# A six-layer decoder on one core: the first layer of the next four elements beside the other five of this four

## The chip, the core and the metric

The kernel runs on one core of a Trainium2 chip. The metric is the device time of one execution in microseconds, from the runs of the unprofiled program; one more execution was profiled. The core has TensorE (matmuls, PE in the rows; its weight loads are PEld), VectorE (DVE), ScalarE (ACT), GpSimd (POOL) and SyncE (SP, which here issues every DMA). Each engine works through its own instructions in order, and they wait for each other by semaphores.

## The reference, cut to what matters

A batch of 64 elements, each 128 tokens by 128 channels, passes six layers, each followed by a residual and a layer norm:

```
x = ln(x + mamba(x))                 # L0_attn, called the mixer
x = ln(x + cross_attention(x, ctx))  # 16 heads, 120 context tokens, mask
x = ln(x + experts(x))               # 8 experts, the best 2 weighted
x = ln(x + self_attention(x))        # 16 heads, causal mask after the softmax
x = ln(x + layer(x, ctx))            # own values, 8-head cross attention, feed-forward
x = ln(x + cells(x))                 # six chained 8-head attentions
```

The mixer projects x to 4352 channels, convolves each over time with 4 taps, applies a silu, and then computes for each of 32 heads the causal product of C and B (64 states each), weighted by `exp` of sums of the step sizes, with its 8 channels of x. The result is gated with `silu(z)` and projected back to 128 channels. Everything is float32.

## The kernel before

All weights are loaded once and stay in SBUF. A trip handles four elements, called slots; 16 trips make the batch. The loop body is the same instructions 16 times. Each element has its own part of `big`, 32 tiles of 128 by 128: a mixer keeps its convolved channels there (tiles 0 to 31), and the later layers keep their activations, scores and expert results in the same tiles. So a slot's later layers can start only when its own mixer is done.

`chain()` lists an element's items in order: the mixer's (`dt`, `z`, nine `conv` jobs of up to four tiles, nine `conv_silu`, `cum`, `turn_xs`, four `ssd` and four `ssd_out`, `gated`, `turn_y`, `mixer_out`), then those of the decoder layers (`qkv`, `blocks`, `scores`, `turn_p`, `pv`, `turn_o`, `project` for each of nine attentions, `experts_up`, `experts_down` and so on). `schedule()` is a planner that runs when the kernel is built: with a nominal duration for each item and engine (`engine_times`) it places the items of the four slots one at a time, and each engine's instructions are then written out in the order of the planned starts (`engine_order`). Its weights are `MIXER_LEAD`, `LEAD`, `NEAR` and the table `URGENCY`.

The engines share the work of a convolution job this way: TensorE projects into a PSUM bank; ScalarE copies four tiles with the last tap and bias (line 976); VectorE adds the other three taps in twelve instructions (line 1220); ScalarE takes a tanh (line 987); GpSimd makes the silu of it in two multiplies of 128 by 512 (lines 1136 and 1137). An `ssd` item makes the decays on TensorE, their exp on ScalarE, and the product with C·B on VectorE (line 1247); an `ssd_out` item accumulates in PSUM (`acc<-xs_N,ring_l`). The gating multiply is line 1258. In the attentions VectorE takes the maximum of the scores and subtracts it (lines 1310 and 1302), and residuals get their bias row in line 1197. Almost all matmuls carry line 692, that of a helper.

TensorE opens each trip with nine matmuls into an unused bank (`WARM_UP`). SyncE loads the residual `x_N` at the trip's start (line 656), the next trip's `x_in_T` when all four mixers are done, the next context when the last cross attention has read it, and stores the output (line 648). It then waits for the store's landing and for all engines (`engines_done`), clears the trip's semaphores and lets the engines go. In the mixers, PSUM `acc[0]` and the `ring_l` buffers are shared by the slots, so their `ssd` items run in the order of the slots.

## Time and profile before

| | |
|---|---|
| median of 3 runs | 10072.23 us (10063.7 to 10092.67) |
| profiled execution | 10072.06 us, span 10069.9 us |
| TensorE matmuls busy | 7757.0 us, 77% |
| VectorE busy | 6391.6 us, 63% |
| ScalarE busy | 4612.8 us, 46% |
| GpSimd busy | 3481.6 us, 35% |
[...]

The span runs from the first to the last instruction. Busy time is the union of an engine's instructions. [...] A float32 matmul stands in the trace as two records, so a trip's 1957 matmuls are 3261 records (a few may be missing).

### The profile page before, as it was taken

What the parts mean: (1) busy time and instruction counts of PE and PEld (TensorE: products, weight loads), DVE (VectorE), ACT (ScalarE), POOL (GpSimd) and SP (SyncE); (2) the same over time, 40 slices, a digit from 0 to 9 for tenths busy, and PEclk for the clock granted to TensorE, in tenths of its full rate; (3) what the DMA queues carried; (4) which work ended last, traced back from release to release, by engine and by line L of the source; (5) the groups of instructions that cost most, each with busy time, mean ns of one, the idle gap of its engine ahead of it and who ended that gap; (6) DMA issues with size and microseconds to landing.
All of it is one profiled execution on the core that took longest, in us unless ns stands there. A gap on an engine that the chain in (4) does not pass through costs nothing. (4 is left out here: it accounts for less than half of the span.)

```text
span 10069.9 us, 148672 instructions
## 1 busy us (share of the span) xinstructions
PE 7757.0 (77%) x52176; PEld 6432.2 (64%) x52176; DVE 6391.6 (63%) x17818; ACT 4612.8 (46%) x11152; POOL 3481.6 (35%) x4246
## 2 busy tenths in 40 slices
PE   6777877778777787777877778777787777877778
PEld 5666766667566675656666567665666656666566
DVE  6566576665766657666576665766657666575665
ACT  4354453534535345353453534535345353453534
POOL 4333243332433324333242332423324233242332
PEclk8788887888878887788877888778787788877878
DMA  1000000000000000000000000000000000000000
GB/s 49 3 3 2 2 3 3 3 2 2 3 3 3 2 2 4 2 3 2 2 4 2 3 2 2 4 2 3 2 3 3 2 3 2 3 3 2 3 1 2
DMA packets 20044, 39.02 MB, mean 4 GB/s; under 512 B 3512, under 2 KB 14144, under 8 KB 18496
## 3 DMA queue, kind: packets, MB, share of 16 engines
q1 hardware_dynamic: 19264, 28.84, 0.9%
q8 instruction: 462, 7.57, 0.3%
q14 instruction: 318, 2.61, 0.1%
HBM read 24.64 MB, written 4.19 MB: 3 GB/s over the span
## 5 line engine op out<-in xcount | busy, mean ns | idle before, releaser
L1220 DVE SCALAR_TENSOR_TENSOR big<-bank,cols,big 128x127 f32<-128x127 f32 (+2 forms) x6144 | 1605.0, 343 | 472.5 <-ACT big L976 469.6
L692 PEld LDWEIGHTS acc<-head_values,big 128*128 128x128 f32 (+1 forms) x11264 | 1508.3, 217 | 73.6 <-issue 70.3
L692 PE MATMUL acc<-head_values,big 128*128 128x64 f32 (+10 forms) x11264 | 1509.4, 295 | 13.2 <-ACT big L1041 5.5
L1136 POOL TENSOR_TENSOR tanh_v<-tanh_v,big 128x512 f32<-128x512 f32 x768 | 974.7, 1269 | 1411.2 <-ACT tanh_v L987 811.2
L1310 DVE TENSOR_REDUCE top_score<-bank 128x4 f32<-128x512 f32 (+1 forms) x1408 | 902.8, 675 | 715.4 <-PE bank L692 713.5
L1126 POOL TENSOR_TENSOR key_blocks<-big,shape_c 128x512 f32<-128x512 f32 (+1 forms) x576 | 589.3, 1029 | 2152.5 <-ACT head_values L1029 1690.9
L1036 ACT ACTIVATE big<-big 128x512 f32<-128x512 f32 (+1 forms) x1408 | 846.6, 622 | 703.5 <-DVE big L1302 693.3
L692 PE MATMUL bank<-x_in_T,in_w 128*128 128x128 f32 x4352 | 775.2, 338 | 293.8 <-DVE big L1220 227.6
L1137 POOL TENSOR_TENSOR big<-tanh_v,big 128x512 f32<-128x512 f32 x768 | 974.3, 1269 | 60.2
L692 PE MATMUL bank<-key_blocks,big 64*128 64x512 f32 (+3 forms) x2816 | 789.3, 801 | 183.1 <-DVE gate L1353 63.2
L692 PEld LDWEIGHTS bank<-x_in_T,in_w 128*128 128x128 f32 x4352 | 682.5, 241 | 387.6 <-DVE big L1220 269.8
L976 ACT ACTIVATE big<-bank,cols 128x128 f32<-128x128 f32 x2048 | 763.5, 472 | 353.0 <-PE bank L692 353.0
L1104 POOL TENSOR_SCALAR rstd<-mv 128x1 f32<-128x1 f32 x640 | 142.3, 222 | 2208.3 <-DVE mv L1185 2206.3
L1302 DVE TENSOR_TENSOR big<-bank,top_score 128x512 f32<-128x512 f32 (+1 forms) x1408 | 898.4, 672 | 0.0
L859 PE MATMUL bank<-shape_c,big 128*128 128x128 f32 (+1 forms) x5632 | 816.9, 297 | 32.9 <-DVE big L1366 20.0
L859 PEld LDWEIGHTS bank<-shape_c,big 128*128 128x128 f32 (+1 forms) x5632 | 708.1, 154 | 124.4 <-issue 63.5
L1041 ACT ACTIVATE big<-bank 128x512 f32<-128x512 f32 (+1 forms) x1152 | 619.0, 600 | 181.1 <-PE bank L859 181.0
L1053 ACT ACTIVATE big<-bank,cols 128x128 f32<-128x128 f32 x1024 | 291.7, 367 | 799.6 <-PE bank L692 799.3
L692 PE MATMUL bank<-big,up_w 128*128 128x128 f32 x4096 | 582.7, 305 | 28.8 <-DVE big L1366 28.8
L692 PEld LDWEIGHTS bank<-big,up_w 128*128 128x128 f32 x4096 | 562.4, 221 | 56.6 <-DVE big L1366 32.5
L1022 ACT ACTIVATE big<-bank,edge_bias,rows 128x128 f32<-128x128 f32 x1152 | 436.8, 459 | 348.0 <-PE bank L692 344.4
L987 ACT ACTIVATE tanh_v<-big 128x512 f32<-128x512 f32 x512 | 318.7, 631 | 502.0 <-DVE big L1220 484.6
(151 smaller groups left out, 13175.1 us busy)
## 6 DMA issues: line engine op xcount, KB each, us to landing
x_in_T<-in_x_T SPq DMA_DIRECT2D x16, 256.0 KB, 2.6
x_N<-in_x SPq DMA_DIRECT2D x16, 256.0 KB, 3.5
out_x<-y SPq DMA_DIRECT2D x16, 256.0 KB, 2.2
ctx_T<-in_ctx_T SPq DMA_DIRECT2D x16, 240.0 KB, 2.5
in_w<-in_w_in SPq DMA_DIRECT2D x1, 2320.0 KB
up_w<-in_up SPq DMA_DIRECT2D x1, 2048.0 KB
misc_w<-in_misc SPq DMA_DIRECT2D x1, 1476.0 KB
edge_w<-in_edge SPq DMA_DIRECT2D x1, 1280.0 KB
```

The lines of the kernel that those rows point to most:

```text
L692: return pe.matmul(o, lhsT, rhs, start=start, stop=stop, skip_group_check=True)
L859: ins = pe.transpose(b[0:a.keys, m * TOK:(m + 1) * TOK], probs(s, j)[:, m, 0:a.keys], ident)
L976: ins = act.activation(v[:, t, :], b[:, t * P:(t + 1) * P], ACT.Identity, scale=col("taps", TAPS * ch + TAPS - 1), bias=col("conv_b", ch))
L1022: ins = act.activation(edge_T(s, i), b[:, i * P:(i + 1) * P], ACT.Identity, scale=rows[:, o:o + 1], bias=edge_bias[:, c:c + 1])
L1036: act.activation(sc, sc, ACT.Exp, scale=what.scale).then_inc(exp_done[s], 1)
L1041: read_out(act.activation(probs(s, j)[0:what.keys], b[0:what.keys, :].rearrange("p (m t) -> p m t", m=4), ACT.Copy), job)
L1126: pool.tensor_tensor(key_blocks[:, o % 2, :, 0:a.keys], keys_T(s)[:, 0:a.keys].unsqueeze(1).to_broadcast(shape), const(f"quad{a.heads}").u ...
L1136: link(pool.tensor_tensor(th, th, u, ALU.mult))
L1137: pool.tensor_tensor(u, th, u, ALU.add).then_inc(silu_done, 1)
L1220: ins = dve.scalar_tensor_tensor(out=v[:, t, back:], in0=b[:, t * P:(t + 1) * P - back], scalar=col("taps", TAPS * ch + TAPS - 1 - back), ...
L1302: read_out(dve.tensor_tensor(probs(s, j)[:, :, 0:a.keys], banks[j], m.unsqueeze(2).to_broadcast([P, 4, a.keys]), ALU.subtract), (kind, n, ...
L1310: dve.tensor_reduce(top_score[:, s, 4 * j:4 * j + 4], banks[j], AX, ALU.max).then_inc(dve_step, 1)
```

## The change

The element's chain is split in two: `mixer_chain()` (the mixer and the norm `x1`) and `decoder_chain()` (all the rest). The program becomes three sections: FIRST holds the four mixers of trip 0, EVERY runs 15 times and holds the decoders of trip i beside the mixers of trip i+1, and LAST holds the decoders of the last trip. The planner makes an order for each. To let both halves live together:

- the convolved channels move out of `big` into one buffer `bc` of 32 tiles that the four slots share, so a slot's convolution job waits until the slot before has used the same tiles (in ScalarE's copy, for the `bc` products of that slot);
- `big` shrinks to 24 tiles a slot; queries, keys and probabilities of the first three attentions move to tiles 2, 3 and 8 on;
- residual, norm statistics and normalised x of the mixer get buffers of their own (`x_res`, `stats_m`, `x1_N`), and the gated result is turned into `z_silu`;
- an `ssd` step waits only for the two convolution jobs it reads, not for the last of all;
- the output store's landing is waited for by VectorE at the start of the next section with decoders, not by SyncE at the end of the trip.

Cut to its core:

```diff
-def chain():
+def mixer_chain():
+    yield ("dt", None, ())
+    yield ("z", None, (("dt", None),))
+    yield ("conv", 1, ())
+    yield ("conv", 5, ())
...
+    for t in range(M_STEPS):
+        yield ("conv", t + 6, ()) if t + 6 < CONV_JOBS else None
+        yield ("ssd", t, (("cum", None), ("conv_silu", t + 1), ("conv_silu", t + 5)))
+        yield ("ssd_out", t - 1, (("ssd", t - 1), ("turn_xs", None))) if t else None
...
+MIXER_FROM = (0.0, 102.7, 80.2, 289.5)
+DECODER_FROM = (104.9, 30.7, 0.0, 0.0)
+MIXER_AHEAD = (103.2, -48.0, -81.5, -437.7)
+DECODER_AHEAD = (-14.8, -8.4, -43.8, -94.2)
+NEAR = 0.49
...
+    def needs(part, s, kind, what, after):
+        for k, w in after:
+            yield (k, w, s)
+        if kind == "conv" and what and s:
+            yield ("ssd", (what - 1) % M_STEPS, s - 1)
+        if kind == "ssd" and (what or s):
+            yield ("ssd", what - 1, s) if what else ("ssd", M_STEPS - 1, s - 1)
+        if kind == "ssd" and what < 2 and s:
+            yield ("ssd_out", what + M_STEPS - 2, s - 1)
+        if kind == "ssd_out" and what == 0 and s:
+            yield ("gated", None, s - 1)
+        if kind == "norm" and what == "x1" and "decoder" in parts:
+            yield ("project", CROSS0, s)
...
+FIRST, EVERY, LAST = Section("mixer"), Section("mixer", "decoder"), Section("decoder")
...
-        big = sb("big", [P, SLOTS, 32, P])
+        big = sb("big", [P, SLOTS, TILES, P])
+        bc = sb("bc", [P, M_BC_TILES, P])
...
                     if c == 0:
                         act.wait_ge(z_ready[s], 1)
+                    elif s:
+                        for odd in range(2):
+                            arrived(act, ("bc", (c - 1) % M_STEPS, s - 1, odd))
...
-                    if t == 0:
-                        pe.wait_ge(silu_done, SILU[("conv_silu", CONV_JOBS - 1, s)] + 1)
+                    pe.wait_ge(silu_done, max(part.silu[("conv_silu", t + 1 + i, s)] for i in (0, M_STEPS)) + 1)
...
+            def store(i):
+                for s in slots:
+                    sync.wait_ge(x_norm[s], LN["x6"] + 1)
+                sync.nop().then_inc(stored, -16)
+                sync.dma_start(out[i], y[:]).then_inc(stored, 16)
+
+            def end_section():
+                sync.wait_ge(engines_done, 4)
+                sync.sem_clear(trip_sems)
+                if "mixer" in now[0].parts:
+                    sync.nop().then_inc(res_loaded, -16)
+                for name in go:
+                    sync.sem_inc(go[name], 1)
+
+            now[0] = FIRST
+            load_residual(0)
+            next_x(1)
+            end_section()
+            now[0] = EVERY
+            with sync.Fori(0, TRIPS - 2) as i:
+                load_residual(i + 1)
+                next_x(i + 2)
+                next_ctx(i + 1)
+                store(i)
+                end_section()
...
+            section(FIRST)
+            with pe.Fori(0, TRIPS - 1):
+                section(EVERY)
+            section(LAST)
```

Counted in the built program, one EVERY section has the old trip's 1957 matmuls and 688 activations, and 8 activation-table loads in place of 9. FIRST has 629 matmuls and LAST 1337 (nine of each are the warm-up).

VectorE before, from the start of a trip on (`bank0` to `bank5` are PSUM banks, `big` takes the convolved channels, `dt3` the step sizes):

```order
L1220 SCALAR_TENSOR_TENSOR big<-bank0,cols,big 128x127 x4
L1220 SCALAR_TENSOR_TENSOR big<-bank0,cols,big 128x126 x4
L1220 SCALAR_TENSOR_TENSOR big<-bank0,cols,big 128x125 x4
L1206 SCALAR_TENSOR_TENSOR dt3<-bank1,sp 128x96
L1220 SCALAR_TENSOR_TENSOR big<-bank2,cols,big 128x127 x4
L1220 SCALAR_TENSOR_TENSOR big<-bank2,cols,big 128x126 x4
L1220 SCALAR_TENSOR_TENSOR big<-bank2,cols,big 128x125 x4
L1220 SCALAR_TENSOR_TENSOR big<-bank3,cols,big 128x127 x4
```

VectorE now, about 35 rows into EVERY (`cum3` are a mixer's running sums, `y`, `x1_N`, `stats` and `mv` the first cross attention's residual and norm, `bc` the shared buffer, `acc1` an attention's result):

```order
L1348 CAST cum3<-cum_rest 32x128
L1305 TENSOR_TENSOR y<-bank3,x1_N 128x128
L1307 TENSOR_TENSOR y<-y,rows 128x128
L1294 BN_STATS stats<-y 128x6
L1295 BN_AGGR mv<-stats 128x2
L1299 TENSOR_SCALAR x_N<-y,mv,rstd 128x128
L1330 SCALAR_TENSOR_TENSOR xs_N<-bank2,cols,xs_N 128x127 x2
L1330 SCALAR_TENSOR_TENSOR xs_N<-bank2,cols,xs_N 128x126 x2
L1330 SCALAR_TENSOR_TENSOR xs_N<-bank2,cols,xs_N 128x125 x2
L1330 SCALAR_TENSOR_TENSOR bc<-bank3,cols,bc 128x127 x4
L1449 RECIPROCAL inv<-acc1 128x16
```

What stood as one block of taps at the front of a trip now stands in pieces between the decoders' attentions and norms.

TensorE before, in a middle stretch where only decoders are left (`up_w` is the experts' first matmul, `head_values` that of probabilities and values, `shape_c` the identity of a transpose):

```order
L692 MATMUL bank1<-big,up_w 128x128 x4
L692 MATMUL acc1<-head_values,big 128x64 x9
...
L692 MATMUL bank2<-big,up_w 128x128 x4
L692 MATMUL bank3<-big,up_w 128x128 x4
L804 MATMUL bank4<-shape_c,big 128x128
L692 MATMUL bank5<-big,misc_w 128x128
L692 MATMUL bank0<-misc_w,big 128x128
L859 MATMUL bank1<-shape_c,big 128x128 x4
```

TensorE now, at the first experts of EVERY (`x_in_T,in_w` is a mixer's projection, `causal_h`, `onehot_h` and `neg_onehot_h` its decays, `bc` its products of C and B):

```order
L768 MATMUL bank4<-x_in_T,in_w 128x128 x4
L768 MATMUL bank5<-misc_w,big 128x128
L768 MATMUL bank0<-big,up_w 128x128 x4
L768 MATMUL bank1<-big,up_w 128x128 x4
L768 MATMUL bank2<-causal_h,ident_h 128x512
L768 MATMUL bank2<-onehot_h,cum3 128x512
L768 MATMUL bank2<-cum3,neg_onehot_h 128x128 x4
...
L768 MATMUL bank4<-bc 128x128
L768 MATMUL bank5<-bc 128x128
```

Projections and decays of the next trip's mixers now stand between one slot's experts and another's.

## Rows read from the trace of the kernel before

**Rows 1.** The page: busy time, share of the span and instructions of each engine.

```profile
PE 7757.0 (77%) x52176; PEld 6432.2 (64%) x52176; DVE 6391.6 (63%) x17818; ACT 4612.8 (46%) x11152; POOL 3481.6 (35%) x4246
```

**Rows 2.** The timeline of SyncE, start and duration in us: residual loads of two trips.

```profile
662.77 0.35 SPq L656 DMA_DIRECT2D x_N<-in_x  x1
...
9441.62 0.34 SPq L669 DMA_DIRECT2D x_N<-in_x  x1
```

**Rows 3.** One trip in five stretches, then whole; the last columns are clock, DMA share, GB/s.

```profile
core 0: us, PE busy (x) PEld busy (x) DVE busy (x) ACT busy (x) POOL busy (x), PEclk, DMA share, GB/s
2542.50:2622.50 80.00, 45.57 (x211) 34.66 (x211) 62.44 (x228) 51.47 (x119) 41.44 (x38) 0.63 0.02 5
2622.50:2765.00 142.50, 124.15 (x1085) 105.54 (x1084) 108.33 (x323) 73.89 (x167) 64.45 (x62) 0.91 0.01 1
2765.00:3005.00 240.00, 176.69 (x997) 149.59 (x998) 144.99 (x368) 71.59 (x190) 76.96 (x116) 0.73 0.01 3
3005.00:3145.00 140.00, 126.01 (x919) 103.07 (x919) 71.52 (x157) 88.30 (x215) 26.54 (x31) 0.99 0.00 1
3145.00:3168.20 23.20, 10.55 (x56) 8.24 (x52) 11.62 (x40) 3.15 (x7) 8.12 (x20) 0.63 0.04 12
...
2542.50:3168.20 625.70, 482.98 (x3261) 401.11 (x3261) 398.90 (x1112) 288.39 (x697) 217.52 (x265) 0.81 0.01 3
```

**Rows 4.** The timeline of all engines from the end of that trip, and the store's landing.

```profile
3158.94 0.45 PE L940 MATMUL bank<-shape_c,big 128*128 128x128 f32 x1 [0.54 <-DVE big L1347]
...
3165.02 0.41 SPq L648 DMA_DIRECT2D out_x<-y  x1
3168.19 0.33 SPq L656 DMA_DIRECT2D x_N<-in_x  x1
3168.29 1.44 POOL L1093 TENSOR_SCALAR key_off<-mask_u 128x480 bf16<-128x480 uint8 x1 [3.81 <-POOLq L604]
...
3171.56 3.81 PE L692 MATMUL bank<-causal_h,ident_h 128*128 128x512 bf16 x9 [12.17 <-issue]
...
3175.21 1.05 PE L692 MATMUL bank<-x_in_T,in_w 128*128 128x128 f32 x8
...
DMA to landing us min/median/max: 2.2/2.2/2.2
```

**Rows 5.** The waits, whole span: engine, line, for whom, us in total, times, longest us.

```profile
ACT big L976 <- PE bank L692: 353.0, 161, 39.4
```

**Rows 6.** Single lines, whole span: duration in ns min/median/max, first and last start.

```profile
L1258 DVE TENSOR_TENSOR xs_N<-xs_N,z_silu x64: 424/942/1468, 136.7 to 9666.4; 128x256 f32<-128x256 f32 x64
L1197 DVE TENSOR_TENSOR y<-y,rows x256: 291/293/1024, 229.5 to 9905.5; 128x128 f32<-128x128 f32 x128
L1413 DVE TENSOR_TENSOR y<-x_N,big x64: 260/292/293, 639.1 to 10064.4; 128x128 f32<-128x128 f32 x64
L1137 POOL TENSOR_TENSOR big<-tanh_v,big x768: 1259/1266/1336, 51.9 to 9802.1; 128x512 f32<-128x512 f32 x192
```

**Rows 7.** The start, up to TensorE's first projection, columns as in rows 3.

```profile
0.00:39.50 39.50, 3.74 (x9) 1.50 (x10) 3.15 (x26) 1.28 (x1) 2.69 (x7) 1.00 0.76 308
```

**Rows 8.** Groups by line of that trip: busy us, mean ns, idle time before them.

```profile
L692 PE MATMUL bank<-x_in_T,in_w 128*128 128x128 f32 x272 | 48.2, 337 | 18.4 <-DVE big L1220 14.1 <-ACT xs_N L967 3.0 <-DVE cum L1238 1.2
L692 PE MATMUL acc<-xs_N,ring_l 128*128 128x64 f32 (+7 forms) x256 | 29.9, 271 | 0.0
L692 PE MATMUL bank<-big 64*128 64x128 f32 x256 | 22.3, 323 | 8.5 <-issue 5.3 <-DVE cum L1238 3.3
L1220 DVE SCALAR_TENSOR_TENSOR big<-bank,cols,big 128x126 f32<-128x126 f32 (+2 forms) x384 | 100.3, 344 | 29.8 <-ACT big L976 29.6
L1220 DVE SCALAR_TENSOR_TENSOR xs_N<-bank,cols,xs_N 128x127 f32<-128x127 f32 (+2 forms) x24 | 6.3, 344 | 0.3 <-ACT xs_N L976 0.3
L1247 DVE TENSOR_TENSOR ring_l<-bank,ring_l 128x512 f32<-128x512 f32 x32 | 20.5, 683 | 6.4 <-PE bank L692 6.4
```

**Rows 9.** The waits of the mixed stretch, 2622.5 to 2765 us.

```profile
POOL tanh_v L1136 <- ACT tanh_v L987: 41.8, 18, 6.2
...
ACT tanh_v L987 <- DVE big L1220: 16.9, 10, 4.7
...
PEld bank L692 <- DVE big L1220: 8.0, 6, 2.6
```

435 lines of the change are left out of this document (241 added, 194 removed).

## The prediction

> **What bounds the kernel now.** I read the page's totals first. No engine is full: TensorE is busy 77% of the span, VectorE 63%, ScalarE 46%, GpSimd 35% [rows 1]. An average of that kind usually hides stages with different limits, so I next looked for the trip. The residual load opens each trip; its first issue inside the loop that follows a full trip is at 662.77 us and the one of the sixteenth trip at 9441.62 us [rows 2]: 14 trips in 8778.9 us, **627.1 us a trip**. The third view cuts one such trip (2542.5 to 3168.2) into five stretches [rows 3]. In the first 80 us only mixers run: VectorE is busy 62.44 of 80 us (78%) and TensorE 45.57, at a granted clock of 0.63. In the next 142.5 us mixers and the first decoders overlap: TensorE 124.15 (87%) at 0.91, VectorE 108.33 (76%). Then 240 us of decoders alone before their last attentions: TensorE 176.69 (74%) at 0.73, VectorE 60%. Then 140 us of the six cells, where TensorE is busy 126.01 (90%) at 0.99 and VectorE only 51%. The last 23 us are the tail. The reader is to see that the two loads never peak together: VectorE is short at the front and TensorE at the back, and in the middle both wait for each other in four chains.
>
> A busy TensorE at half clock is not working at the full rate, so I weigh its busy time by the granted clock of the stretch: 45.57x0.63 + 124.15x0.91 + 176.69x0.73 + 126.01x0.99 + 10.55x0.63 = 402 us of full-clock work, of which 3.81 us is the warm-up at the trip's start [rows 4]. So a trip holds **398 us of TensorE work and 399 us of VectorE work** [rows 3] in 627 us. By the same weight TensorE works at 0.36 of its full rate in the first stretch, 113/142.5 = 0.79 in the mixed one, 0.54 in the third and 0.89 in the cells.
>
> **The change, part by part.**
>
> *Work per trip: no change.* The steady section has as many matmuls, VectorE and ScalarE instructions as the old trip (one table load fewer); the mask copies and the x1 normalisation only move. What is added is one section of mixers alone in front and one of decoders alone at the end, while the middle one runs 15 times in place of 16: total work is the same, in a different order.
>
> *The steady section.* Eight chains (four decoders, four mixers of the next trip) now start together. The lower bound is 399 us (VectorE) or 398 us (TensorE); nobody gets both engines full. The nearest rows are two. The mixed stretch is the very kind of work that the new section holds all along, and it reached 0.79 of TensorE's rate; but it had one or two decoders beside the mixers. The cells have four decoders at one place and reached 0.89, with an idle VectorE. I take the middle, **0.84**: 398/0.84 = 474 us. VectorE would then be busy 84% too, above the 76% of the mixed stretch; that is where I choose, because a chain that waits for one engine leaves seven others to fill it. Bounds: 398/0.89 = 447 us, and 399/0.76 = 525 us if VectorE gets no better filled than in the mixed stretch.
>
> *The boundary of a trip.* Now TensorE ends its last transpose at 3159.4 and starts the first projection at 3175.2, 15.8 us later [rows 4]. The store of the output is issued at 3165.02 and the next trip's first load at 3168.19, since SyncE waits for the store's landing (2.2 us) before it lets the engines go. The new SyncE waits only for the engines and VectorE waits for the store when the next decoder section starts, so 3.2 us of this go away at most; I take 13 us. The rest, the last element's three normalisations in a row, the restart (3168.3 to 3171.6) and the warm-up, stays.
>
> *The shared buffer of convolved channels.* A ScalarE copy of convolution job c of element s must now wait until element s-1 has used the tiles of c: eight jobs in three hand-overs, 24 waits a trip, and behind each in ScalarE's order stand exps and evictions of decoders. The trace of before has no such wait. From below it costs nothing, when the planner puts the copy late enough (its order knows the rule). From above, by the nearest row: these copies waited 353.0 us in 161 waits for TensorE, 2.2 us each [rows 5], so 24 x 2.2 = 53 us. I take nothing in the centre, since ScalarE is busy 288 of 474 us and the tiles come free one by one; the 53 us goes into the range.
>
> *Mixer silus beside decoder adds.* The gating multiply of two SBUF operands takes 424 ns at best, 942 in the median and 1468 at worst; the add of a bias row, also of two SBUF operands, mostly 293 and once in a while 1024; the last add, which runs when GpSimd has nothing to do, never over 293 [rows 6]. The extra, up to 1.04 us, is about one GpSimd multiply of 1.27 us [rows 6]. There are some 40 such VectorE instructions in a trip. Now mixers' silus lie beside the decoders' adds: 16 bias rows and 16 other adds at up to half the gating's mean extra of 0.52 us give some 8 us; I put **5 us** on the path, bounds 0 and 40 x 1.04 = 42 us. [...]
>
> So a steady section is 474 + 13 + 5 = **492 us**.
>
> *The loads.* The residual, x and context loads stay 2 to 4 us each on an idle queue. SyncE now waits for the last convolution before the context's load; both are done long before the section's end. Nothing.
>
> *The first section.* The start until the first real projection is 39.5 us, as now [rows 7]. Mixers alone: VectorE's share is 100.3 + 6.3 + 20.5 us for taps and decay products [rows 8] and 21 us for the smaller groups, 148 us. At the 78% of the mixer-only stretch this is 190 us, with a tail 195 us. TensorE's clock there is low, but it is not the limit.
>
> *The last section.* Decoders alone: of a trip's 3261 matmul records, 1025 are mixers' (the 272, 256 and 256 of [rows 8] and eight smaller groups), 2236 decoders'. The three decoder-only stretches did 997 + 919 + 56 = 1972 of these in 403.2 us; 2236 take 457 us, tail included.
>
> **The sum.** 39.5 + 195 + 15 x 492 + 457 = 8071.5 us of span. The profiled execution took 10072.06 us for a span of 10069.9, 2.2 us around it, and the median of the three runs is 10072.23, so the two need no correction: **8074 us**, against 10072.
>
> **Rivals.**
> (a) *Both engines interlock.* An in-order VectorE at 84% and an in-order TensorE at 84% hold each other up as in the mixed stretch. For it: there, with plenty of mixer work at hand, TensorE's weight loads still waited 8.0 us for VectorE's taps, and ScalarE and GpSimd longer for the other three [rows 9]. Price: 525 + 13 = 538 us a trip, 39.5 + 195 + 15 x 538 + 457 + 2 = 8764 us.
> (b) *TensorE fills as in the cells.* [...] Price: 447 + 13 = 460 us, in sum 7594 us. Against: in the cells nothing else wanted VectorE.
> (c) [...] Every one of the 40 instructions meets a silu, and VectorE is always late: 487 + 42 = 529 us, in sum 8629 us. Against: GpSimd is busy only 217.52 us of a trip [rows 3].
> (d) *Slower than before: the hand-over of the shared buffer.* ScalarE stands at a convolution copy until the element before is read, decoders' exps queue behind it, and TensorE starves. It must add more than 133 us to my 492 (break-even is 625 us a section), which is 5.5 us exposed at each of 24 hand-overs; at 6 us: 492 + 144 = 636 us, 10,234 us in sum. Against: 2.2 us is the mean wait there now.
> (e) *The overlap is on paper only.* The order is fixed from nominal times; where an item comes late, the queue behind it stands, and a trip is mixers and then decoders, 195 + 457 less the overlap of today: no change, 10,070 us.
>
> **How the numbers follow.** Forecast, around 492 us a section: 0.60. (a) 0.19, (b) 0.12, (c) 0.04, (d) 0.03, (e) 0.02. The forecast's own spread with a section of 475 to 515 us is 7820 to 8420. The range reaches to (b)'s 7594 and to most of (a): 7600 to 8750; what lies beyond is about 0.15. A measurement of this kernel tells about 0.3%, 30 us, from no change. Faster by more than that: 0.95; within it: 0.02 (e); slower: 0.03 (d).
>
> **What would show it.** The residual loads of the steady loop should stand 492 us apart (475 to 515). In a section TensorE should be busy 85 to 90% at a clock over 0.9 without any stretch of 60 us under 0.75; VectorE near 82%, evenly. ScalarE's waits before its convolution copies should stay under 55 us a section. Output store and next load should be less than 3 us apart. Adds of two SBUF operands should show medians up to 0.5 us longer. First section 195, last 457 us. It is wrong if the period is over 540 (then look for whom TensorE waits in the first 200 us of a section) or if the clock stays at 0.8.

## The result and the profile after

The changed kernel takes **9141.94 us** in the median of four runs (9119.88 to 9160.99), against 10069.49 us for the kernel before beside it: a ratio of 0.908, interval 0.9065 to 0.9096. It is faster, as forecast, but by less than half of what was forecast (928 us where 1998 were expected, for 8074 us), and outside the range (7600 to 8750).

The page of the changed kernel (profiled execution 9143.08 us) answers to [rows 1]: busy time, share and instructions of each engine, then the granted clock in 40 slices.

```profile
span 9141.1 us, 149001 instructions
...
PE 7374.6 (81%) x52185; PEld 6153.9 (67%) x52185; DVE 6304.3 (69%) x17818; ACT 4547.3 (50%) x11137; POOL 3487.9 (38%) x4246
...
PEclk7898898988989888898888988889788898888978
```

The instructions are all but the same; every engine is fuller by 3 to 6 points, TensorE at 81 and not at the 85 to 90% that was announced. The timeline of SyncE (start, duration) answers to [rows 2]. A residual load opens each section: 246.01 is the first of the steady loop, 8680.40 the store that closes it.

```profile
246.01 0.35 SPq L700 DMA_DIRECT2D x_res<-in_x  x1
...
801.03 0.35 SPq L700 DMA_DIRECT2D x_res<-in_x  x1
...
8119.00 0.34 SPq L700 DMA_DIRECT2D x_res<-in_x  x1
...
8680.40 457.77 SPq L720 DMA_DIRECT2D out_x<-y  x2
```

From 801.03 to 8119.00 are 13 sections: **562.9 us each** (555 to 567), where 492 were forecast. The first section takes 206.5 us (39.5 to 246.0; forecast 195), the last 457.8 us from store to store (forecast 457). Of the 1068 us that the forecast is short, 15 x (562.3 - 492) = 1055 lie in the steady section.

One steady section in stretches, then the first and the last section, columns as in [rows 3]:

```profile
3619.95:3660.00 40.05, 27.98 (x140) 20.69 (x141) 20.49 (x60) 17.19 (x36) 11.62 (x15) 0.67 0.04 12
3660.00:3740.00 80.00, 66.50 (x500) 57.60 (x498) 62.87 (x187) 42.59 (x111) 42.55 (x40) 0.87 0.00 1
3740.00:3900.00 160.00, 115.88 (x789) 99.49 (x790) 126.84 (x357) 67.39 (x170) 69.71 (x74) 0.81 0.00 1
3900.00:4120.00 220.00, 195.83 (x1454) 160.75 (x1453) 143.40 (x399) 130.17 (x320) 71.64 (x100) 0.95 0.00 1
4120.00:4183.26 63.26, 51.24 (x384) 43.05 (x383) 40.55 (x112) 26.51 (x61) 22.42 (x36) 0.85 0.04 12
3619.95:4183.26 563.31, 457.43 (x3261) 381.58 (x3261) 394.15 (x1112) 283.84 (x696) 217.94 (x265) 0.87 0.01 3
39.50:246.00 206.50, 154.44 (x1031) 133.26 (x1031) 142.09 (x496) 103.84 (x240) 95.72 (x89) 0.74 0.01 2
8680.40:9141.00 460.60, 357.95 (x2229) 297.02 (x2229) 250.89 (x616) 183.50 (x456) 122.13 (x177) 0.80 0.01 2
```

The trace has TensorE's granted clock at two levels, 1.0 of the full one and 0.5 (271 stretches of each in the changed kernel), and a row gives their mean. (Before the first such record, at 41.6 us in the kernel before, a row prints 1.00: the nine warm-up matmuls of [rows 7] take 4.00 us there, as those below do at 0.50 with 4.02.) To weigh by it is borne out where equal matmuls ran at both levels: in fill2 below, 26 dummies in a row take 3.00 us at 1.00 and 23 take 5.07 us at 0.50, 109 and 213 ns from start to start in the median. Weighed so, TensorE's work is 27.98x0.67 + 66.50x0.87 + 115.88x0.81 + 195.83x0.95 + 51.24x0.85 = 400 us, as before (402). So a section of 563 us is 400 us of work, 57 us lost at the lower clock and 106 us of TensorE idle; a trip before was 402 + 81 + 143. The overlap took 24 us of lost clock and 37 us of idle time. The reader is to see the third stretch: 160 us in which VectorE is busy 79%, TensorE 72%, and the clock is 0.81, which is 0.59 of TensorE's full rate. The forecast had no such stretch.

The boundary, timeline of all engines (compare [rows 4]):

```profile
3610.45 1.08 PE L768 MATMUL bank<-misc_w,z_silu 128*128 128x128 f32 x4
...
3611.60 0.18 DVE L1295 BATCH_NORM_AGGREGATE mv<-stats 128x2 f32<-128x6 f32 x1
...
3612.75 0.45 POOL L1218 TENSOR_TENSOR big<-big,rows 128x128 f32<-128x128 f32 x1
...
3613.28 0.32 POOL L1203 TENSOR_SCALAR rstd<-mv 128x1 f32<-128x1 f32 x1
...
3618.57 0.41 SPq L720 DMA_DIRECT2D out_x<-y  x1
3619.95 0.33 SPq L700 DMA_DIRECT2D x_res<-in_x  x1
...
3623.59 4.02 PE L768 MATMUL bank<-causal_h,ident_h 128*128 128x512 bf16 x9 [12.06 <-issue]
...
3627.40 0.64 PE L884 MATMUL bank<-shape_c,x_N 128*128 128x128 f32 x2
```

Store to load is 1.4 us instead of 3.2, but TensorE's last matmul (3611.5) now stands 7.0 us before the store, not 5.6: 15.9 us of boundary, nothing gained (forecast 13). The three rows in the middle show where it went. The last element's statistics are ready at 3611.8, but GpSimd has another element's bias adds next in its order (until 3613.2) and takes the statistics up only at 3613.28. Before the change the last element was alone at this place.

ScalarE's wait before the convolution copies, whole span, answers to [rows 5]; the single lines (ns min/median/max) to [rows 6]:

```profile
ACT bc L1065 <- PE bank L768: 326.5, 243, 6.5
```

```profile
L1368 DVE TENSOR_TENSOR xs_N<-xs_N,z_silu x64: 424/425/427, 113.9 to 8663.5; 128x256 f32<-128x256 f32 x64
L1307 DVE TENSOR_TENSOR y<-y,rows x256: 291/293/1179, 278.0 to 8975.8; 128x128 f32<-128x128 f32 x128
```

And five of TensorE's waits, whole span (for whom, us in total, times, longest):

```profile
PE bank L884 <- DVE x_N L1299: 330.4, 117, 5.8
PE bank L768 <- issue: 300.8, 112, 12.4
PE bank L768 <- DVE bc L1330: 245.0, 155, 4.6
...
PE bank L884 <- ACT xs_N L1053: 77.5, 15, 5.2
...
PE bank L768 <- ACT xs_N L1053: 49.2, 31, 1.8
```

The first is late data: a transpose behind a layer normalisation. The second is mostly the start of a section. The third to fifth are something else. Line 1330 are a convolution's taps and 1053 the tanh of z; no matmul reads what they write at that point. What TensorE waits for is the PSUM bank that they are reading: job number i may only use bank i mod 6. The timeline shows the worst one:

```profile
3743.32 0.23 ACT L1046 ACTIVATE sp<-sp 128x32 f32<-128x32 f32 x1
...
3746.05 1.00 DVE L1299 TENSOR_SCALAR x_N<-y,mv,rstd 128x128 f32<-128x128 f32 x1 [0.32 <-POOL rstd L1205]
...
3746.98 0.24 DVE L1316 SCALAR_TENSOR_TENSOR dt<-bank,sp 128x96 f32<-128x96 f32 x1
...
3747.31 0.38 ACT L1052 ACTIVATE z_silu<-bank 128x256 f32<-128x256 f32 x1 [3.76 <-DVE dt L1316]
...
3747.70 1.28 ACT L1053 ACT_TABLE_LOAD   x1
...
3748.99 0.38 ACT L1053 ACTIVATE xs_N<-bank 128x256 f32<-128x256 f32 x1
...
3749.43 0.47 PE L884 MATMUL bank<-shape_c,x_N 128*128 128x128 f32 x1 [5.18 <-ACT xs_N L1053]
```

The transpose of x_N could start at 3747.1 by its data; it starts 2.3 us later, when a bank comes free that the softplus, its sum and two table loads of 1.28 us each kept. The softplus was done at 3743.55, and its sum came only at 3746.98, behind other items in VectorE's order: the order on another engine also sets how long a bank is held.

In the experiments I put each pause of TensorE over 0.1 us down to a bank where the read-out of that job's bank ended within 0.35 us of the first matmul, and to data otherwise, from the semaphore events of 13 sections. For the changed kernel: **27 us a section behind banks, 67 behind data, 12 at the boundary**. This split depends on its rule. Taken by the tile that the last releaser of each pause wrote, banks have 29 us here, 26 in fill2, 33 in retunedfill, 16 in poolplan and 3 in alloc, where my counts below have 30, 40, 23 and 4; so it is good to some 7 us, and a smaller difference says nothing.

### The profile page after: what moved, and what is told of

It reads as the page before. It is cut to its first block and busy times, and to the rows that moved or that the text cites. A ratio compares the mean times of both kernels' runs of the same rounds, so it can differ in the third digit from the quotient of the medians.

```text
span 9141.1 us, 149001 instructions
## 1 busy us (share of the span) xinstructions
PE 7374.6 (81%) x52185; PEld 6153.9 (67%) x52185; DVE 6304.3 (69%) x17818; ACT 4547.3 (50%) x11137; POOL 3487.9 (38%) x4246
## 5 line engine op out<-in xcount | busy, mean ns | idle before, releaser
L1330 DVE SCALAR_TENSOR_TENSOR bc<-bank,cols,bc 128x127 f32<-128x127 f32 (+2 forms) x6144 | 1610.2, 338 | 206.2 <-ACT bc L1065 205.5
L1228 POOL TENSOR_TENSOR key_blocks<-big,shape_c 128x512 f32<-128x512 f32 (+1 forms) x576 | 593.2, 1031 | 1789.1 <-ACT head_values L1118 1434.0
L1238 POOL TENSOR_TENSOR tanh_v<-tanh_v,bc 128x512 f32<-128x512 f32 x512 | 650.8, 1271 | 769.4 <-ACT tanh_v L1076 767.4
L1065 ACT ACTIVATE bc<-bank,cols 128x128 f32<-128x128 f32 x2048 | 772.1, 465 | 332.1 <-PE bank L768 326.5
L768 PE MATMUL bank<-key_blocks,big 64*128 64x512 f32 (+3 forms) x2816 | 747.0, 761 | 198.2 <-DVE bc L1330 63.1
L768 PE MATMUL bank<-x_in_T,in_w 128*128 128x128 f32 x4352 | 688.6, 311 | 86.8 <-DVE big L1485 36.9
L768 PEld LDWEIGHTS bank<-x_in_T,in_w 128*128 128x128 f32 x4352 | 631.3, 224 | 148.3 <-DVE big L1485 44.6
L1239 POOL TENSOR_TENSOR bc<-tanh_v,bc 128x512 f32<-128x512 f32 x512 | 650.9, 1271 | 40.1
L1142 ACT ACTIVATE big<-bank,cols 128x128 f32<-128x128 f32 x1024 | 294.3, 381 | 581.0 <-PE bank L768 580.8
L768 PEld LDWEIGHTS acc<-xs_N,ring_l 128*128 128x128 f32 x4096 | 550.1, 216 | 42.8 <-issue 31.4
L768 PE MATMUL acc<-xs_N,ring_l 128*128 128x64 f32 (+7 forms) x4096 | 571.5, 300 | 3.1 <-DVE ring_l L1357 3.1
```

Of the source, the lines that this page charges most:

```text
L768: return pe.matmul(o, lhsT, rhs, start=start, stop=stop, skip_group_check=True)
L1065: ins = act.activation(v[:, t, :], b[:, t * P:(t + 1) * P], ACT.Identity, scale=col("taps", TAPS * ch + TAPS - 1), bias=col("conv_b", ch))
L1142: ins = act.activation(u[:, t, :], b[:, t * P:(t + 1) * P], ACT.Identity, scale=0.5, bias=col("e1", 4 * what + t))
L1228: pool.tensor_tensor(key_blocks[:, o % 2, :, 0:a.keys], keys_T(s, a)[:, 0:a.keys].unsqueeze(1).to_broadcast(shape), const(f"quad{a.heads}" ...
L1238: link(pool.tensor_tensor(th, th, u, ALU.mult))
L1239: pool.tensor_tensor(u, th, u, ALU.add).then_inc(silu_done, 1)
```

## Experiments

Theories: **T**, TensorE's work sets the section; **V**, VectorE's does; **C**, the clock that TensorE loses when it pauses; **P**, the six PSUM banks (**N** their number, **R** their rotation); **O**, the fixed order, in which each engine stands at the item named next. Columns two and three are means over the 13 steady sections. Each ratio is against the kernel before, run beside it.

| run | us a section | TensorE busy, clock | median us | ratio (interval) |
|---|---|---|---|---|
| changed kernel | 562.9 | 457, 0.87 | 9141.94 | 0.908 (0.9065 to 0.9096) |
| serial | 679.0 | 519, 0.78 | 10904.78 | 1.081 (1.0788 to 1.0833) |
| taps | 550.6 | 460, 0.86 | 8954.41 | 0.8891 (0.8863 to 0.8918) |
| decay | 579.2 | 468, 0.82 | 9424.5 | 0.9363 (0.9339 to 0.9387) |
| nopow | 559.3 | 459, 0.87 | 9044.07 | 0.899 (0.8974 to 0.9005) |
| fill | 545.3 | 475, 0.92 | 8902.99 | 0.8835 (0.8811 to 0.8858) |
| fill2 | 539.3 | 481, 0.94 | 8759.99 | 0.8696 (0.8682 to 0.8711) |
| decayfill | 553.2 | 470, 0.91 | 9008.27 | 0.8938 (0.8921 to 0.8955) |
| tapsfill | 528.3 | 467, 0.93 | 8604.4 | 0.8521 (0.8497 to 0.8545) |
| dtearly | 560.8 | 453, 0.87 | 9110.07 | 0.9032 (0.9017 to 0.9047) |
| dtfill | 548.1 | 480, 0.93 | 8885.91 | 0.883 (0.8809 to 0.8852) |
| ring5 | 607.5 | 483, 0.84 | 9862.52 | 0.978 (0.9764 to 0.9797) |
| ring5fill | 593.2 | 502, 0.91 | 9584.38 | 0.9505 (0.9491 to 0.952) |
| retuned | 553.8 | 452, 0.88 | 9024.12 | 0.897 (0.8943 to 0.8997) |
| retunedfill | 543.0 | 473, 0.93 | 8819.32 | 0.8754 (0.874 to 0.8769) |
| alloc | 556.4 | 464, 0.85 | 9023.89 | 0.8952 (0.8933 to 0.8971) |
| poolplan | 552.4 | 457, 0.87 | 8993.03 | 0.8909 (0.8894 to 0.8923) |
| allocfill | 528.2 | 483, 0.94 | 8582.58 | 0.8507 (0.8493 to 0.8521) |
| **planallocfill** | 515.7 | 468, 0.97 | 8403.64 | 0.8328 (0.8316 to 0.834) |

A section can be split into four parts, in us: the work itself at full clock, what TensorE's busy time is longer for the lower clock, the dummy matmuls that some runs add, and TensorE's idle time. Each matmul is weighed with the clock granted while it ran, mean of the steady sections; the work comes out between 396 and 403 us, so a difference of 4 us in a part says nothing.

| run | work | lost to the clock | dummies | idle | dummies and idle |
|---|---|---|---|---|---|
| kernel before | 398 | 86 | | 143 | 143 |
| changed kernel | 399 | 59 | | 105 | 105 |
| serial | 399 | 120 | | 160 | 160 |
| ring5 | 399 | 84 | | 124 | 124 |
| retuned | 398 | 54 | | 101 | 101 |
| alloc | 396 | 68 | | 93 | 93 |
| fill2 | 403 | 22 | 56 | 58 | 115 |
| ring5fill | 400 | 38 | 63 | 91 | 155 |
| retunedfill | 401 | 28 | 43 | 70 | 113 |
| allocfill | 400 | 23 | 59 | 45 | 105 |
| **planallocfill** | 401 | 8 | 59 | 48 | 106 |

The last column is the time in which TensorE has no real work.

### What the overlap is worth

> Undoes the overlap and nothing else: the steady section's plan starts the four mixers only after the four decoders (the two lists of mixer weights), so every engine's order is decoders first, then mixers. If the overlap is what the change brings: a section is the decoders alone (458 us in the last section now) plus the mixers alone (206.5 us in the first) less one boundary of 16 us and some 10 us of tails that overlap, about 640 us, in sum 246 + 15 x 640 + 458 = 10.3 ms, 2% slower than the kernel before. If something else of the change brought the time (the boundary, the store that is waited for later, smaller buffers): under 600 us a section, below 9.7 ms.

```diff
-MIXER_FROM = (0.0, 102.7, 80.2, 289.5)
+MIXER_FROM = (2000.0, 2000.0, 2000.0, 2000.0)
-MIXER_AHEAD = (103.2, -48.0, -81.5, -437.7)
+MIXER_AHEAD = (80.0, 60.0, 40.0, 20.0)
```

679 us: without any overlap a section is 116 us longer, 61 of them by the clock and 55 by idle time. That is more than the whole change brought (64), since the kernel before overlapped mixers and decoders too, within a trip; so this run shows that the overlap is needed, and not that nothing else in the change brought or cost time. It is 39 us over the 640 that I expected and 15 over the plain sum of first and last section (664). Two stretches of a section, cut where the first convolutions come:

```profile
2283.02:2730.00 446.98, 343.38 (x2197) 281.78 (x2197) 247.05 (x600) 179.54 (x451) 117.69 (x168) 0.84 0.01 2
2730.00:2962.24 232.24, 171.34 (x1064) 143.51 (x1064) 154.44 (x513) 106.62 (x245) 99.75 (x97) 0.68 0.02 4
```

The mixers' part runs at a clock of 0.68, lower than in the first section (0.74). Why the mixers alone take longer here was not followed further.

### Whose work is on the path: take some away

> Leaves out one of the three VectorE passes of every convolution (its tap is not added), the order on every engine unchanged. In a steady section of 563 us VectorE is busy 394 us; this takes some 38 us of it away (the 128x125 group is 35.2 us and its share for the first two tiles 2.4). Theory V (VectorE's throughput sets the section): 525 us a section, 8.54 ms in all. Theory T (TensorE's work and its clock set it): under 5 us a section, at least 9.05 ms. Theory O (no engine's throughput but the chains in their fixed order set it: each engine waits for the one item its order names next): about a third of what is taken, 12 us a section, 8.94 ms.

```diff
-                    for back in range(1, TAPS):
+                    for back in range(1, TAPS - 1):
```

33 us less of VectorE's work (394 to 361) gave 12.3 us, a third: V falls, O's number is hit. (With dummies in both kernels, fill and tapsfill, it is 17.0 us, half.)

> Leaves out the two 512-column bf16 matmuls of every decay bank (the causal fill and the row sums), 64 a section and 27.5 us of TensorE's busy time (13.7 us for the one group, 13.8 for the other), the order unchanged. Theory T: 27 us a section less, 8.73 ms. Theory V: at most 3 us a section, 9.10 ms. Theory O: about a third, 9 us a section, 9.0 ms.

```diff
-                        mm(b[:], ident_h[:], causal_h[...], stop=False)
-                        mm(b[:], cum3[:, s, :], heads..., start=False, stop=False)
...
-                                     cum3[:, s, :], start=False, stop=(m == 3))
+                                     cum3[:, s, :])
```

All three theories were wrong, in sign: with 64 wide matmuls less a section, it took **16 us longer**. One of its sections, against the changed kernel's above:

```profile
1989.72:2570.05 580.33, 468.70 (x3197) 398.71 (x3197) 393.56 (x1112) 281.86 (x696) 217.94 (x265) 0.82 0.01 3
```

TensorE is busy 11 us more with less to do: at a clock of 0.82, its remaining work is slower. T falls with it, and the clock became the main suspect.

> Leaves out GpSimd's two steps of the decoders' 36 layer normalisations of a section (the power that makes the reciprocal deviation): VectorE subtracts the mean and multiplies by 1 as soon as its own statistics are there. TensorE's, ScalarE's and VectorE's work is the same; only the latency falls, by about 1.0 us at each (3616.91 to 3617.89 us in the timeline of the changed kernel), and 28 us of GpSimd's time. Theories V and T (throughput of an engine): under 4 us a section, at least 9.08 ms. Theory O (TensorE stands in its fixed order at an item whose data come late: 24.5 us of its idle time a section lie before the transposes behind these normalisations): 12 to 18 us a section less, of it 3 at the boundary, and a higher granted clock: 8.87 to 8.95 ms.

```diff
-                    if name is not None:
+                    if False:
...
-                    dve.wait_ge(rstd_ready[s], LN[name] + 1)
-                    dve.tensor_scalar(dst, y[:, s, :], mv[:, s, 0:1], rstd[:, s, 1:2], ALU.subtract, ...)
+                    dve.wait_ge(y_stats[s], LN[name] + 1)
+                    dve.tensor_scalar(dst, y[:, s, :], mv[:, s, 0:1], const("tri")[:, P - 1:P], ALU.subtract, ...)
```

1 us less latency behind each of 36 normalisations gave 3.6 us in the mean: O's 12 to 18 are missed, and V and T, which said under 4, are hit; the wait for late x_N is made of more than that step. In the last section, decoders alone, the same edit gave 27 us (430.4 instead of 457.8): there the latency does count. But its sections come in two kinds, 546 to 548 and 561 to 563 us, of the same instructions:

```profile
1915.56:2463.34 547.78, 449.71 (x3261) 376.41 (x3261) 390.26 (x1112) 283.41 (x696) 189.79 (x193) 0.88 0.01 3
6371.69:6934.85 563.16, 462.79 (x3261) 387.60 (x3261) 392.26 (x1112) 283.40 (x696) 189.75 (x193) 0.86 0.01 3
```

15.4 us apart, 13.1 of them in TensorE's busy time at a clock of 0.88 against 0.86. Within one kernel, the section is longer mostly by what the clock takes.

### The clock, held up with dummy work

> Adds 334 dummy matmuls of 256 bf16 columns to the steady section, in claimed PSUM banks in front of 51 jobs where TensorE was idle for data 62 us in all, as many as fill that idle time to about two thirds; nothing else changes. They are there to keep the granted clock up. Theory C (the 60 us a section that TensorE's busy time costs at half clock are on the path): granted clock of the section from 0.87 to above 0.93, 25 to 30 us a section less, 8.70 ms. Theory O: the clock rises as well, but it gives back at most 8 us a section, and the dummies that are not over when the data come cost as much: 9.0 to 9.25 ms. Theory V: no gain, 9.14 ms or more.

```diff
+FILL = {5: ..., 11: ..., 15: ..., ...}
...
                 if n > 1:
                     pe.wait_ge(bank_read[b], n - 1)
+                for _ in range(FILL.get(now[0].jobs.index(job), 0) if now[0] is EVERY else 0):
+                    mm(bank[b][:, 0:256], ident_h[:], causal_h[:, :].unsqueeze(1).to_broadcast([P, 2, P]))
```

The dummies go into a bank already claimed, whose real matmul then starts afresh. What is computed stays the same. 17.6 us a section came off, between the two theories' numbers, with the clock at 0.92.

> The dummies of the filled kernel, with 140 more where TensorE still paused for data in the steady section (474 in all, 65 jobs), and the same in the first (327) and the last section (521), where the granted clock is 0.74 and 0.80. Theory C: clock of the steady section from 0.92 to 0.95 and 5 us a section less (540), first and last section 30 us less together: 8.79 ms. Theory O: with the clock near full the steady section already takes what its order takes, the further dummies only delay late items: 545 to 550 us a section, 8.87 to 8.95 ms.

```diff
-FILL = {5: ..., ...}
+FILL = {'FIRST': {...}, 'EVERY': {...}, 'LAST': {...}}
```

Theory C's number (8.79 ms forecast, 8.76 measured). Steady section 539 us, and the last section, decoders alone, 423.6 us instead of 457.8:

```profile
8331.40 423.60 SPq L721 DMA_DIRECT2D out_x<-y  x2
```

A section of it:

```profile
4013.08:4552.67 539.59, 481.71 (x3735) 397.47 (x3735) 394.54 (x1112) 282.99 (x696) 217.95 (x265) 0.94 0.01 3
```

A dummy is 0.11 us at full clock (109 ns from start to start where the granted clock is 1.00), so 474 of them are 53 us; 481.71 x 0.94 = 453, less 53 = 400 us of real work again. The lost clock is now some 28 us by this product (24 with each matmul weighed by itself, 22 of them on the real work), the idle time 58. **Held up, the clock gives back 24 us of the 71** by which the changed kernel's 563 us exceed the forecast of 492. The dummies do not all fit into the pauses: dummies and idle time together are 115 us, where the idle time was 105.

> Both edits together: the 64 wide matmuls of the decay banks left out (which alone made a section 16 us longer, 579 against 563, at a granted clock of 0.82) and the 334 dummies in front of late data (which alone gave 545 at 0.92). Theory C (leaving out work was slower only because the clock fell): with the clock held up the missing 27.5 us of TensorE's work show as a gain, 530 to 545 us a section, 8.67 to 8.9 ms. If it was something else in that kernel (values that are not finite, other waits), it stays as much slower than the filled kernel as it was before, 561 us a section, 9.14 ms.

The edits are the diffs of decay and of fill, together. 553 us, beside the 545 of fill: with the clock mostly held, leaving the 27.5 us out is still no gain. The clock is still a little lower (0.91 against 0.92), so it is not cleanly out of the way; what is left of the sign is open.

> One tap left out and the 334 dummies. Alone they gave 12.3 and 17.6 us a section. Theory C with O (separate causes): they add up, 30 us a section, 533 us, 8.69 ms. If the missing taps' gain was itself cut by a falling clock (0.864 to 0.854 there): more than the sum, 525 us or less, 8.57 ms. If both act on the same waits: 542 us, 8.83 ms.

The edits are the diffs of taps and of fill. 528.3 us, 34.6 less than the changed kernel where the two alone sum to 29.9. Separate causes, with a little of the taps' gain freed from the clock.

### The PSUM banks

> The rotation of PSUM banks uses five of the six banks, the order of the work unchanged. Theory P (the banks bind): TensorE's idle time behind banks, 27 us a section now, at least doubles, 30 us a section more or over 9.6 ms. Theory O: the same order has each bank wait for the read-out a whole rotation ago, which was mostly long done: under 10 us a section more, at most 9.3 ms. Theory C adds that where TensorE pauses more the clock falls too, so the loss would be larger than the added idle time.

```diff
-RING = 6
+RING = 5
+PLAN_RING = 6
```

The planner goes on with six banks, so the order stays. 607.5 us: **one bank less costs 45 us a section**, TensorE idle 124 us instead of 105 and busy 483 instead of 457 at a clock of 0.84. P's total is met and C's addition holds: 19 of the 45 us are idle time and 26 busy time at the lower clock. P had the banks' idle time at least double; by the tiles of the releasers it rose from 29 to 47 us.

> Five banks in the rotation and the dummies of the second filled kernel. One bank less had cost 45 us a section (607.5), with the clock at 0.83. If that was mostly the banks themselves: 539 + 35 = 574 us a section or more, 9.29 ms. If half of it was clock that the longer pauses lose: 560 us, 9.08 ms.

The edits are the diffs of ring5 and of fill2, with the same dummies. 
593 us against 539 with the same dummies: 54 us, more than with the clock free. The clock is not full here (0.91 against 0.94) and has 17 us of the 54; 40 us are dummies and idle time. So the bank's price is mostly not clock in disguise.

> The bank of the z and dt projection is emptied at once: ScalarE copies z and dt to SBUF in the softplus item, and the tanh of z later reads SBUF. The bank was held 5.9 us in the mean and stood before the bank that TensorE waited for (8.4 us of TensorE's idle time a section behind dt banks, 14.4 behind convolution banks). One small ScalarE copy more per element; the same order. Theory P (the fixed rotation of six PSUM banks sets the section): 8 to 12 us a section less, 8.96 to 9.02 ms. Theories V and O: within 3 us a section of 563, 9.10 to 9.19 ms, since TensorE would wait for the next item's data instead.

```diff
...
+                    act.activation(z_silu[:, s, :], b[:, 0:M_INNER], ACT.Copy, scale=0.5)
+                    act.activation(dt_raw[:, s, :], b[:, M_INNER:M_INNER + M_HEADS], ACT.Copy)
-                    link(act.activation(sp[:, s, 0, :], b[:, M_INNER:M_INNER + M_HEADS], ACT.Abs))
+                    read_out(act.activation(sp[:, s, 0, :], b[:, M_INNER:M_INNER + M_HEADS], ACT.Abs), ("dt", s))
...
```

2 us: P's 8 to 12 are missed, and V and O are hit. TensorE's waits of it:

```profile
PE bank L885 <- DVE x_N L1300: 403.0, 127, 5.8
...
PE bank L769 <- DVE bc L1330: 251.8, 154, 4.9
```

Both waits for line 1053 are gone (127 us in all), and the wait for x_N rose from 330 to 403: TensorE is released earlier and stands at the next item of its order.

> The early-emptied dt bank (which alone took 2 us a section: TensorE's idle time behind dt banks went from 8.4 us to nothing, and its idle time for data rose by 10 us) with dummies placed by its own idle times, 399 in the steady section, 252 in the first, 425 in the last. If the idle time that moved from a bank to data was lost for want of something else to do in a fixed order, it can now at least be filled: clock 0.93, 540 us a section and 25 us less in the first and last, 8.77 ms. If bank and clock act on the same waits: 545 us a section, 8.86 ms.

The edits are the diff above and the dummies in three tables. 
548 us, no better than fill alone (545). One held bank mended does not add. Its dummies are not those of fill, so 3 us between them say little.

> The same order of the work on every engine and the same six PSUM banks, but a bank table in place of the fixed rotation: each job takes the bank that was read out longest ago by the times in the trace of the changed kernel (428 of the jobs of a steady section get another bank than job number modulo 6). Theory R (what costs is not the number of banks but their fixed rotation, in which a job stands behind one long-held bank while others are free; 27 us of TensorE's idle time a section were behind banks): 20 to 30 us a section less, and the clock rises with it: 535 to 545 us, 8.72 to 8.88 ms. Theory N (the number of banks itself binds): less than 8 us a section, 9.02 ms or more. Theory O: the idle time goes from banks to data, as with the early-emptied dt bank: 3 us a section, 9.10 ms.

```diff
-        self.turn = {job: (i % RING, i // RING + 1) for i, job in enumerate(self.jobs)}
+        banks = [int(b) for b in BANKS["".join(parts)]]
+        self.turn = {job: (b, banks[:i + 1].count(b)) for i, (job, b) in enumerate(zip(self.jobs, banks))}
```

Its waits of TensorE:

```profile
PE bank L886 <- DVE x_N L1301: 477.5, 134, 6.7
...
PE bank L770 <- DVE bc L1332: 6.6, 2, 3.9
```

The waits for banks under convolutions fall from 245 us to 6.6; by my count banks cost 4 us a section instead of 27. So six banks were enough: the rotation left some free while TensorE stood before another, and N falls by this count, though its number (under 8 us) is hit and R's (20 to 30) missed. For the section gains only 6.6 us: waits for data rose from 67 to 76 us, and the clock fell. Idle time is 13 us less, the time lost to the clock 9 us more:

```profile
1909.16:2465.58 556.42, 464.54 (x3261) 392.02 (x3261) 392.56 (x1112) 282.72 (x696) 217.39 (x265) 0.85 0.01 3
```

> The bank table and the same order, with dummies by that kernel's own idle times for data (523 in the steady section, 401 in the first, 621 in the last). There TensorE's idle time behind banks had gone from 27 to 4 us, its idle time for data risen from 67 to 76, the clock fallen from 0.864 to 0.848, and a section was only 6.6 us shorter. Theory C with R (the freed bank time was eaten by the lower clock): with the clock near full the banks' part shows too, 525 to 530 us a section against the 539 of the dummies with the rotation, 8.57 ms. Theory O (the order alone decides what is left): 537 to 540 us, 8.76 ms.

The diff is that of the bank table with that of the dummies. 528.2 us. Against the dummies in the rotation (539.3) the free choice of banks is worth **11 us** once the clock is held; alone it showed 6.6. This gain is time without real work (115 to 105 us); the clock is as in fill2. A section of it, with 523 dummies where fill2 had 474:

```profile
3950.78:4478.79 528.01, 482.17 (x3784) 403.66 (x3784) 393.11 (x1112) 282.18 (x696) 217.56 (x265) 0.94 0.01 3
```

### The order

> The same work and the same rules, another order in the steady section: the planner's weights were searched again, now with an offset for every single item, until its own nominal times gave a section of 519.5 us where they give 527.1 for the changed kernel. The nominal times assume TensorE at full clock; what they say of the chip is what is tested. Theory O (the order is the limit): 7 us a section less, 556, in sum 9.04 ms. Theory C: the granted clock, of which the planner knows nothing, decides more than that; the section lands anywhere between 548 and 575 us, and on the longer side if the clock is below 0.86: 8.92 to 9.32 ms.

```diff
...
+EXTRA = {('decoder', 1, 31): ..., ...}
...
-                choices.append((..., -rest - URGENCY.get(chains[of][k][0], 0), part, s))
+                choices.append((..., -rest - URGENCY.get(chains[of][k][0], 0)
+                                - (EXTRA.get((part, s, k), 0) if both else 0), part, s))
```

The other weights are new too. 554 us: 9 less, where the plan promised 7.6. O's number is nearly hit, but C's range (548 to 575) holds it too: 5 of the 9 us are busy time at a clock of 0.88 instead of 0.87, and 4 are idle time.

> The searched order (554 us a section alone, 9 less than the changed kernel) with dummies by its own idle times: 376 in the steady section, 363 in the first, 562 in the last. If order and clock are separate causes: 539 less 9, 530 us a section, and 8.63 ms. If the order's gain was in fact a gain of clock (0.868 against 0.864 in the whole run): 538 us, 8.75 ms.

That diff, and the dummies in three tables. 
543 us, 4 more than fill2: the gain is not there with the dummies, as the second theory said. By my count banks now cost 40 us a section (30 in fill2), data 18: a likely reason is that in the rotation the new order has its slack behind banks, where no dummy can be put (376 dummies fitted, against 474). No run tests that reason by itself.

> The planner chooses the bank of each job as it places it (the one that is released first by its own times), and its weights were searched again under that rule, with an offset for every item: 508.5 us by its nominal times, against 527.1 for the changed kernel and 519.5 for the searched order in the rotation, which measured 554. If measured sections follow the plan as there (35 us above it): 543 us, 8.84 ms. If the clock eats the gain as with the bank table: 552 us, 8.97 ms.

```diff
+        mine = sorted(range(RING), key=lambda b: (released[b], b))[:banks_of(kind, what)]
+        for b in mine:
+            released[b] = end
+        turns.extend(mine)
```

552 us: the second number, but not for the reason given with it, since the clock is 0.87 as in the changed kernel. Its banks are chosen by the planner's nominal times, and by my count they still cost 23 us a section, data 61; the measured read-out times of the bank table had left 4.

> All three together: the order of poolplan (552 us a section alone), its banks reassigned by its own measured read-out times, and 497 dummies in its idle times. If order, banks and clock are separate: the order's 9 to 10 us of gain on top of the bank table with dummies, 519 us a section, 8.45 ms. If the order's gain vanishes once the clock is held, as it did in the rotation (543 against 539): 528 to 532 us, 8.6 ms.

The diffs of poolplan, of the bank table and of the dummies together. 
**515.7 us a section, 8403.64 us in all**, better than either expectation and the fastest version: 17% under the kernel before, 8% under the changed one. With bank table and dummies the new order and its own 497 dummies gain 12.5 us over allocfill. Its page, and a section:

```profile
PE 7583.3 (90%) x60583; PEld 6304.4 (75%) x60583; DVE 6316.5 (75%) x17818; ACT 4525.0 (54%) x11137; POOL 3482.5 (41%) x4246
...
PEclk9999999999999999999999999999999999999999
```

```profile
3848.14:4363.74 515.60, 469.30 (x3758) 390.93 (x3758) 394.48 (x1112) 282.82 (x696) 217.78 (x265) 0.97 0.01 3
```

The clock row is nines throughout, for the first time. And that is the whole gain: against allocfill the time lost to the clock falls by 15 us (23 to 8), while dummies and idle time stay (105 and 106). In the new order TensorE's pauses are no shorter in sum; they lie elsewhere, and with its dummies in them the clock stays up. Which of the two does it, the order or the new places of the dummies, no run separates.

## Why the prediction was wrong

*The work per trip does not change.* Right: 400 us of TensorE at full clock and 394 of VectorE. (The 398 of the forecast took the warm-up off at its full 3.81 us, though the granted clock was 0.52 from 3171.56 to 3175.20; 2 us.)

*The steady section at 0.84 of TensorE's full rate.* This step failed. It measured 400/(563 - 16) = 0.73. I took the middle of two rows, 0.79 and 0.89, and wrote that "a chain that waits for one engine leaves seven others to fill it". In the terms of the sum, 398/0.84 leaves 76 us for all that is not work, and the section without its boundary has 147: 57 at the lower clock and 90 of TensorE's idle time. Seven chains may be ready, but TensorE takes only the one its list names, and only into the bank its number names; so it pauses 105 us a section (27 behind banks, 67 behind data, 12 at the boundary), and its clock stands at 0.87 with such pauses.

Three things were taken off one after the other, each on top of the last: dummies in the pauses 23.6 us (562.9 to 539.3), the bank table 11.1 (to 528.2), the new order 12.5 (to 515.7); 24 us of the 71 stay. The dummies were placed anew each time, so each step holds that too. The split of the section says what came off: in the first step 37 us of lost clock, at the price of 9 us more of dummies and idle time; in the second 10 us of that time; in the third 15 us of lost clock. From first to last the time lost to the clock fell from 59 to 8 us, and the time without real work is 106 us as it was 105. So what the runs won back is nearly all clock. These pauses alone (106) are more than the 94 us that the forecast of 492 left for everything but work, and no run with the whole work brought them under alloc's 93.

The rates of [rows 3] were no general rates either: they were the best stretches of an order in which just these items met well, and in the new section the third stretch falls to 0.59. What an edit is worth depends on what was mended before it: the bank choice gives 6.6 us with the clock free and 11 with it held, a searched order 9, nothing or 12.5.

*Rival (a), interlock.* Nearest in time (538 against 563; its own price of 8764 us already lay outside the range of 8750), and its mechanism was partly there: VectorE 79% and TensorE 72% in the bad stretch. But VectorE's throughput alone is not the limit: of the removed taps' 33 us, 12 came back, and 17 with dummies in both kernels.

*The clock.* I expected it over 0.9 in a section, by itself. It rose from 0.81 to 0.87 only (over the whole span from 0.811 to 0.864). The two rates that I took hold clocks of 0.91 and 0.99 [rows 3], so 0.84 assumes a clock of about 0.95, and rival (b), with the rate of the cells, one of 0.99. No term priced a lower one, and 57 to 59 us a section went to it.

*"It is wrong if the period is over 540 (then look for whom TensorE waits in the first 200 us)".* That was the right place: stretches two and three.

*The boundary, 13 us.* 15.9: the store's 1.8 us came, and went again in the last element's normalisations, which stood behind another element's adds in GpSimd's order.

*The shared buffer, nothing; rival (d).* Right: the waits before the copies are 326.5 us in the whole span, less than before (353.0, [rows 5]), and the matmul that ended them was in every case the projection into the bank that is copied, never a product of the slot before. A second buffer was not run; that the hand-overs cost nothing rests on the trace, which cannot show what a planner without this rule would have ordered.

*Mixer silus beside decoder adds, 5 us.* Right in direction for the adds and small, the other way for the gating. In the kernel before, 32 of the 64 gating multiplies ran beside a silu multiply of GpSimd and took 1.46 us, the other 32 met no GpSimd instruction and took 0.42:

```profile
2645.82 1.26 POOL L1136 TENSOR_TENSOR tanh_v<-tanh_v,big 128x512 f32<-128x512 f32 x1 [2.64 <-ACT tanh_v L987]
2645.90 1.46 DVE L1258 TENSOR_TENSOR xs_N<-xs_N,z_silu 128x256 f32<-128x256 f32 x1
```

In the new order GpSimd is idle during all 64, and each takes 425 ns (median of [rows 6]: 942). The bias adds keep their median of 293, but 76 of the 256 are slow where 48 were, every one beside a GpSimd instruction of 128x128 or wider; their extra time grows from 17 to 33 us in the whole span, 1 us a section, and the gating's falls from 33 us to nothing. VectorE's busy time in a section fell from 398.9 to 394.2. Of the adds that were not slow, 62 ran beside GpSimd instructions of 128x1 alone, and took 291 to 300 ns. Why a VectorE instruction takes longer beside a wide one the trace does not show. What was wrong is the count of meetings, which the new order sets.

*First and last section.* 206.5 for 195: VectorE was busy 69% (142.09 of 206.50), not the 78% that I took. 457.8 for 457: the count of matmuls times the rate of decoders alone was right. The order of that section is like the old stretches, so the old rate held; a hit to 1 us is in part luck, since dummies (423.6) and the normalisations' latency (430.4) move the same section by 30 us. The method was good where the order stayed, and failed where it was new.

*Rival (e), overlap on paper only.* Refuted by the sections themselves, 563 us against the 627 of a trip before; serial shows what no overlap costs, 116 us.

## What to carry to other kernels

A rate read from the best stretches of an old schedule is no rate of a new one. In engines that run fixed lists, ask for every wait whether it is for data or for a buffer whose turn it is, and price the buffers' rotation separately. An edit that shortens waits can lose part of its gain to TensorE's clock (the bank table: 13 us less idle time, 9 us more lost to the clock); with dummy matmuls in the idle time (here worth 24 us of 563 by themselves, at a clock of 0.94 instead of 0.87) the clock is held, and more of the edit can show (11 us of the bank table instead of 6.6). After each step split the section again into work, lost clock and time without work: a step can gain by another part than the one it was made for, as the new order did here. A fixed rotation over a few PSUM banks can stop a job behind one long-held bank while others are empty (27 us a section here); a table by the measured read-out times took that to 4 us, a choice by the planner's nominal times to 23.

## What was not expected of the hardware

Leaving out 64 matmuls of 512 bf16 columns a section made it 16 us longer, at a granted clock of 0.82 instead of 0.87. Two sections of one kernel with the same instructions differ by 15.4 us, with the clock at 0.88 and 0.86 (nopow). And 474 dummy matmuls a section, 53 us of work at full clock, made it 24 us shorter (fill2).
